# A decoder layer in fp32: SyncE's queue takes the context loads and residual stores, both ends of attention are rebuilt, and the orders of all engines are laid out anew

## The edit

SyncE now issues, in each turn, a context load, the self transpose, a residual store and the cross transpose; the context of the first two batches is loaded at the start. The cross weights come already transposed from the host, so the kernel no longer turns them. The preparation of the self weights is put inside the engines' lists, ahead of the stages that use them, and small tables are loaded on ScalarE's queue. Constants are made in another order and by other engines. At the far end, the small groups scatter two batches in a turn; the first expert's weights are loaded during attention, into buffers that lie where `x_all` is, once those batches are stored; they are split there, and the first expert's rows are loaded before the block change. The orders of PE, ACT, DVE, POOL and SP are all new.

```diff
+PRELOADED = 2
...
 
 
 PE_ORDER = order_of("""
-    c4.rows_b a1.project_v a2.weigh c4.turn_max_b c3.project_v c4.columns_b a2.turn_back a1.rows_a c4.weigh
-    a2.turn_o a1.turn_max_a c4.turn_back a2.project_out c4.turn_o a1.columns_a c3.rows_a a0.turn_x r5.turn
-    c4.project_out c3.turn_max_a r5.logits a1.rows_b c3.columns_a c2.turn_x r6.rank a0.project_qk
-    a1.turn_max_b c2.project_qk a1.columns_b
+    r7.rank a1.project_qk a2.turn_max_b c3.project_qk a2.columns_b c4.rows_b a1.project_v a2.weigh
+    c4.turn_max_b c3.project_v c4.columns_b a2.turn_back a1.rows_a c4.weigh a2.turn_o a1.turn_max_a
+    c4.turn_back a2.project_out c4.turn_o a1.columns_a c3.rows_a r5.turn a0.turn_x c4.project_out
+    c3.turn_max_a r5.logits a1.rows_b c3.columns_a c2.turn_x
 """)
 ACT_ORDER = order_of("""
-    c5.exp_a r8.gate a2.split_qk c8.keep a3.exp_b a2.split_v c4.split_qk a3.take_o c5.exp_b c4.split_v
-    c3.split_ctx c5.take_o a3.turned_o c2.load c5.turned_o a2.exp_a r6.turned a1.split_x c3.split_x
+    a2.split_x r8.gate c4.split_x c5.exp_a a2.split_qk a3.exp_b a2.split_v c4.split_qk a3.take_o c5.exp_b
+    c3.split_ctx c4.split_v c5.take_o a3.turned_o c5.turned_o a2.exp_a r6.turned
 """)
 DVE_ORDER = order_of("""
-    a1.norm_aggr c5.turned_max_b r7.which_float c4.split_qk a0.norm_stats r8.limit a3.invert r7.one_hot
-    r7.chosen a3.normalize r8.place a2.max_a r6.norm_apply a2.turned_max_a c5.invert c5.normalize r7.total
-    a1.norm_apply a3.residual c3.norm_stats c3.norm_aggr c4.max_a c3.norm_apply c4.turned_max_a c5.residual
-    r6.logits a1.split_x r6.top a2.max_b r6.which r7.ranks c3.split_x r5.norm_stats r5.norm_aggr
-    a2.turned_max_b r7.rank_of a1.split_qk c3.rotate c4.max_b
+    c6.residual r8.total a2.split_x r7.logits r7.top a3.max_b r7.which r8.ranks c4.split_x a3.turned_max_b
+    r6.norm_stats r6.norm_aggr a2.split_qk c4.rotate c5.max_b c5.turned_max_b r8.rank_of r8.limit r8.place
+    a1.norm_apply r7.which_float r7.one_hot r7.chosen c4.split_qk a3.invert a3.normalize a2.max_a
+    a0.norm_stats a2.turned_max_a r6.norm_apply c5.invert a0.norm_aggr c5.normalize a3.residual c3.norm_stats
+    c3.norm_aggr c4.max_a c3.norm_apply c4.turned_max_a
 """)
 POOL_ORDER = order_of("""
-    r6.gap a0.norm r5.norm c2.split_ctx c2.norm r7.scatter r6.gates c2.rotate
+    c4.rotate c3.split_ctx r6.norm r8.scatter c3.norm r7.gates a0.norm r6.gap
 """)
 SP_ORDER = order_of("""
-    c5.turn a2.turn
+    c2.load a1.turn c7.keep c3.turn
 """)
 MAX_LAG = max(lag for order in (PE_ORDER, ACT_ORDER, DVE_ORDER, POOL_ORDER, SP_ORDER) for _, lag, _ in order)
 
 
 GROUPED = ("gap", "gate", "gates", "which_float", "one_hot", "chosen", "total", "rank", "ranks", "rank_of", "limit", "place")
+
+
+def scattered_in(i):
+
+    g = GROUP_OF[i]
+    k = i - GROUP_END[g] - 1 + GROUPS[g]
+    return GROUP_END[g] + (k if GROUPS[g] == GROUPS[0] else k // 2)
 
...
+        def load_weights(sp, i):
             s_w1, s_w2, s_b1, s_b2 = loaded
-            sp.dma_start(w1_raw, W1[0].rearrange("(j c) n -> c j n", c=P)).then_inc(s_w1, 16)
-            sp.dma_start(b1_rows[:], b1.rearrange("e (m p) -> (e m) p", p=P)).then_inc(s_b1, 16)
-            sp.dma_start(w2_raw, W2[0].rearrange("(m c) n -> c m n", c=P)).then_inc(s_w2, 16)
-            sp.dma_start(b2_t[:], b2.rearrange("(a e) d -> a e d", a=1).broadcast_to([P, EXPERTS, DIM])).then_inc(s_b2, 16)
+            if i == 0:
+                sp.dma_start(w1_raw, W1[0].rearrange("(j c) n -> c j n", c=P)).then_inc(s_w1, 16)
+                sp.dma_start(b1_rows[:], b1.rearrange("e (m p) -> (e m) p", p=P)).then_inc(s_b1, 16)
+            elif i == 1:
+                sp.dma_start(w2_raw, W2[0].rearrange("(m c) n -> c m n", c=P)).then_inc(s_w2, 16)
+            else:
+                sp.dma_start(b2_t[:], b2.rearrange("(a e) d -> a e d", a=1).broadcast_to([P, EXPERTS, DIM])).then_inc(s_b2, 16)
+
+        def load_rows(sp):
+            for h in range(2):
+                start = h * (CAP // 2)
+                sp.dma_start(expert_rows[h][:], xg[start:start + CAP // 2, :].rearrange("(t p) d -> p t d", p=P)).then_inc(s_rows[h], 16)
+
+        def act_first(a, s_kept):
+            a.wait_ge(loaded[0], 16)
+            a.wait_ge(s_kept[0], 16 * 8)
+            a.activation(flat[0], w1_raw.rearrange("p j n -> p (j n)"), ACT.Copy).then_inc(split[0], 1)
+
+        def act_second(a, s_kept, s_b1T, b1_turned):
+            a.wait_ge(loaded[1], 16)
+            a.wait_ge(s_kept[2], 16 * 8)
+            a.activation(flat[2], w2_raw.rearrange("p m n -> p (m n)"), ACT.Copy).then_inc(split[2], 1)
+            a.wait_ge(s_b1T, 1)
+            a.activation(b1_t[:], b1_turned, ACT.Copy).then_inc(s_b1t, 1)
+
+        def dve_first(d, s_kept):
+            d.wait_ge(split[0], 1)
+            d.wait_ge(s_kept[1], 16 * 8)
+            d.tensor_tensor(flat[1], w1_raw.rearrange("p j n -> p (j n)"), flat[0].bitcast(F32), ALU.subtract).then_inc(split[1], 1)
+
+        def pe_first(pe, bank, s_b1T):
+            pe.wait_ge(loaded[2], 16)
+            n = EXPERTS * HIDDEN // P
+            pe.transpose(bank[:, 0:n], b1_rows[:], ident[0:n, 0:n]).then_inc(s_b1T, 1)
...
-            def load():
-                reuse(e, v["ctx_lo"], b - 1)
-                if b > 1:
-                    e.wait_ge(s_ctx[b % 2], 16 * (b // 2))
-                e.dma_start(ctx_now[:, b % 2], ctx[b]).then_inc(s_ctx[b % 2], 16)
-
-            def keep():
-                after(e, v["x_out"], b)
-                e.dma_start(out[b * SEQ:(b + 1) * SEQ, :], xb(b)).then_inc(s_kept, 16)
...
+            def load():
+                if b < PRELOADED:
+                    return
+                reuse(e, v["ctx_lo"], b - 1)
+                if b > 1:
+                    e.wait_ge(s_ctx[b % 2], 16 * (b // 2))
+                e.dma_start(ctx_now[:, b % 2], ctx[b]).then_inc(s_ctx[b % 2], 16)
+
+            def keep():
+                after(e, v["x_out"], b)
+                e.dma_start(out[b * SEQ:(b + 1) * SEQ, :], xb(b)).then_inc(s_kept[b // 8], 16)
...
-            sp.dma_start(x_all[:, 0:1, :], x[0:1].rearrange("b s d -> s b d")).then_inc(s_first, 16)
+            load_x(sp, 0)
             for i, w in enumerate((*w_self, *w_cross)):
-                sp.dma_start(w_raw[i], w.rearrange("(j o) c -> o j c", o=P)).then_inc(s_w[i], 16)
-            for i, w in enumerate(b_self):
-                sp.dma_start(bias_raw[:, i, :], w.rearrange("(a d) -> a d", a=1).broadcast_to([2, DIM])).then_inc(s_bias, 16)
-            sp.dma_start(cos_t[:], rope_cos).then_inc(s_const, 16)
-            sp.dma_start(sin_t[:], rope_sin).then_inc(s_const, 16)
-            sp.dma_start(wr_t[:], Wr.rearrange("(j c) e -> c j e", c=P)).then_inc(s_const, 16)
-            sp.dma_start(br_t[:], br.rearrange("(a e) -> a e", a=1).broadcast_to([P, EXPERTS])).then_inc(s_const, 16)
-            sp.dma_start(x_all[:, 1:, :], x[1:].rearrange("b s d -> s b d")).then_inc(s_rest, 16)
+                if i < 4:
+                    sp.dma_start(w_raw[i], w.rearrange("(j o) c -> o j c", o=P)).then_inc(s_w[i], 16)
+                elif i < 7:
+                    sp.dma_start(w_raw[i], w).then_inc(s_w[i], 16)
+                else:
+                    sp.dma_start(w_out["c"], w).then_inc(s_w[i], 16)
+            for b in range(PRELOADED):
+                sp.dma_start(ctx_now[:, b % 2], ctx[b]).then_inc(s_ctx[b % 2], 16)
+            load_x(sp, 1)
             sp.wait_ge(s_zeros, 1)
             for i in range(EXPERTS):
-                sp.dma_start(xg[i * CAP:(i + 1) * CAP, :].rearrange("(p r) d -> p (r d)", p=P),
-                             empty[:].rearrange("p r d -> p (r d)")).then_inc(s_zero, 16)
-
-            turns(sp, SP_ORDER, sp_layer, None)
-            sp.wait_ge(s_wT, 8)
-            load_first(sp)
-            sp.wait_ge(s_kept, 16 * BATCH)
+                zero_rows(sp, i)
+            turns(sp, SP_ORDER, sp_layer, None, ahead={("c", "keep", 24 + 2 * i): [lambda i=i: load_weights(sp, i)] for i in range(3)})
+            for g, m in enumerate(GROUPS):
+                sp.wait_ge(s_scat[g], m * TOPK * 16)
+            load_rows(sp)
+            for k in s_kept:
+                sp.wait_ge(k, 16 * 8)
...
+            def high(k):
+                e.wait_ge(s_wT, k + 1)
+                dst = w_out["a"] if k == 3 else w_hi["a"][:, :, k, :]
+                e.activation(dst, banks4["c"][:, k, :].rearrange("p (j o) -> p j o", j=KT), ACT.Copy).then_inc(s_whi, 1)
+
+            def cross_high():
+                for k in range(3):
+                    e.wait_ge(s_w[4 + k], 16)
+                    e.activation(w_hi["c"][:, :, k, :], w_raw[4 + k], ACT.Copy).then_inc(s_chi, 1)
+
+            ahead = {("a", "split_qk", 0): [lambda: high(0), lambda: high(1)], ("a", "split_v", 0): [lambda: high(2), cross_high],
+                     ("a", "take_o", 0): [lambda: high(3)],
+                     ("r", "turned", 30): [lambda: act_first(e, s_kept)]}
```

(195 more changed lines are left out.)

103 lines of the change are left out of this document (40 added, 63 removed).

## What the kernel has to compute

```python
x = x + self_attention(layernorm(x))          # fake_quant(wq, wk, wv, wp), biases
x = x + cross_attention(layernorm(x), ctx)    # Wq, Wk, Wv, Wo; apply_rope on q and k
xn = layernorm(x)                             # 4096 tokens
topv, topi = top_k(xn @ Wr + br, 2); gates = softmax(topv)
# each expert takes its first 1024 tokens, in token order
h = gelu(einsum('ecd,edh->ech', xn[buf], W1) + b1)     # 256 -> 1024
out = einsum('ech,ehd->ecd', h, W2) + b2               # 1024 -> 256
x = x + scatter_add(out * gate)
```

## Baseline

| | |
|---|---|
| median of 3 runs | 1080.35 us (1074.98 to 1081.56) |
| the profiled execution | 1077.96 us, span 1075.0 us |
| TensorE busy | 930.8 us, 87% |
| VectorE, ScalarE, GpSimd busy | 707.0, 484.2, 430.5 us |
| x load, one issue | 3968 KB |
| rows filled at the start | 8 issues of 1040 KB |
| expert weights, each matrix | 1024 KB, 8.1 us to landing |
| transposing DMAs between 300 and 408 us | 4.3 to 4.5 us to landing |

### Profiler output for the unedited kernel

How to read it: one execution, slowest core, us unless ns; L and a number is a source line. 1 busy time by engine, 2 the same in 40 slices (tenths; PEclk the granted TensorE clock), 3 DMA queues, 4 the chain that set the end, 5 groups by cost and what they waited for, 6 DMA issues and landing times. The chain is left out here.

```text
span 1075.0 us, 25548 instructions
## 1 busy us (share of the span) xinstructions
PE 930.8 (87%) x9797; PEld 776.6 (72%) x9797; DVE 707.0 (66%) x1878; ACT 484.2 (45%) x835; POOL 430.5 (40%) x598
## 2 busy tenths in 40 slices
PE   2379899998999899999998642999999999999996
PEld 2256777777777677777776421888888889898886
DVE  7247788887888778888887521656555555546553
ACT  2134555555555555656555211443434433334342
POOL 4011213233335334434433552427354454545372
PEclk8589999999999999999999755999999999999999
DMA  9723525444354444535444511316060605244232
GB/s 312 284 56 60 89 56 95 76 80 99 91 105 94 87 95 95 103 78 104 89 84 73 172 46 48 111 28 157 1 157 5 152 10 147 39 117 104 53 36 24
DMA packets 182067, 99.72 MB, mean 93 GB/s; under 512 B 137587, under 2 KB 176824, under 8 KB 180817
## 3 DMA queue, kind: packets, MB, share of 16 engines
q1 hardware_dynamic: 160464, 75.30, 29.7%
q0 software_dynamic: 12288, 14.69, 7.8%
q10 hardware_dynamic: 9216, 8.39, 2.4%
HBM read 37.41 MB, written 29.62 MB: 62 GB/s over the span
## 5 line engine op out<-in xcount | busy, mean ns | idle before, releaser
L1027 PE MATMUL o_bank<-w_hi,g_hi 128*128 128x256 f32 x512 | 150.6, 294 | 11.3 <-DVE g_lo L1135 11.3
L1055 ACT ACTIVATE act_out<-h_bank,b_now 128x512 f32<-128x512 f32 x128 | 87.3, 689 | 151.9 <-PE h_bank L1010 135.2
L1027 PE MATMUL o_bank<-w_hi,g_lo 128*128 128x256 f32 x512 | 146.3, 286 | 0.0
L1027 PE MATMUL o_bank<-w_lo,g_hi 128*128 128x256 f32 x512 | 146.2, 286 | 0.0
L1096 POOL TENSOR_TENSOR w_lo<-w_raw,w_hi 128x2048 fp32r<-128x2048 f32 x15 | 69.1, 4607 | 142.5 <-ACT w_hi L1068 79.5
L1133 DVE CAST g_hi<-act_out 128x512 fp32r<-128x512 f32 x128 | 87.2, 681 | 49.7 <-ACT act_out L1055 49.5
L1107 POOL DMA_INDIRECT out<-yw,token x64 | 104.7, 1636 | 16.3 <-issue 16.1
L1027 PEld LDWEIGHTS o_bank<-w_hi,g_hi 128*128 128x128 f32 x512 | 98.6, 193 | 16.3 <-DVE g_lo L1135 16.2
L1158 DVE TENSOR_TENSOR y<-o_bank,b_t 128x256 f32<-128x256 f32 x64 | 27.2, 425 | 118.2 <-PE o_bank L1027 118.0
L1010 PE MATMUL h_bank<-xT_hi,w_hi 128*128 128x512 f32 x256 | 101.9, 398 | 2.6 <-issue 2.6
L718 POOL TENSOR_TENSOR rot<-rope 128x512 f32<-128x512 f32 x32 | 40.7, 1272 | 152.7 <-DVE rope L587 152.7
(11 more groups left out here) (206 smaller groups left out, 2350.5 us busy)
## 6 DMA issues: line engine op xcount, KB each, us to landing
w_raw<-in_L_ffn_W SPq DMA_DIRECT2D x16, 1024.0 KB, 8.1
expert_rows<-r_xn SPq DMA_DIRECT2D x8, 1040.0 KB, 17.5
rows<-expert_rows SPq DMA_DIRECT2D x16, 520.0 KB, 4.3
ctx_now<-in_ctx ACTq DMA_DIRECT2D x32, 128.0 KB, 2.7
out<-x_all ACTq DMA_DIRECT2D x32, 128.0 KB, 1.7
x_all<-in_x SPq DMA_DIRECT2D x1, 3968.0 KB, 16.1
expert_rows<-r_xn,r_sidx POOLq DMA_INDIRECT x64, 2.5
b_t<-in_L_ffn_b SPq DMA_DIRECT2D x1, 1024.0 KB, 10.7
```

The costliest lines, as they stand in the source:

```text
L1027: mm = pe.matmul(o_bank[r % 2][:, 0:DIM], l[:, m, r * P:(r + 1) * P], w[:, m, :], start=k == 0, stop=k == 3 * MT - 1)
L1055: a.activation(act_out[m % 2][:], h_bank[m % 4][:], ACT.Gelu, bias=b1_now[:, m:m + 1]).then_inc(gelu_s, 1)
```

## A guess before measuring

It took TensorE to set the pace in the middle of attention, busy 100.43 of 108 us, leaving at most 7.6 us. Sum: 4 + 2 + 9 + 4 - 4 = 15 us less, 1065 us, range 1046 to 1081.

## On the chip

Faster: a run takes 1.3% less time than it did.

| | before | after |
|---|---|---|
| median of 3 runs | 1080.35 us | 1064.76 us (1061.54 to 1068.07) |
| ratio | | 0.9865, 95% interval 0.9834 to 0.9895 |
| the profiled execution | 1077.96 us, span 1075.0 us | 1068.07 us, span 1066.3 us |
| TensorE busy | 930.8 us | 931.0 us |
| data moved | 99.72 MB | 99.72 MB |

The change takes 15.6 us off, at the same work. The profiled execution after is the slowest of its three, so its span is only 8.7 us shorter.

The account below looks back on a forecast made before the run.

Parts of the forecast that it names:

- the 4 back: Seam: VectorE's 2.29 us split ahead of the last batch's normalization, and weight loads ahead of late transposes, cost 4 us.
- Paired scatters, 9 us: Seam: pairing leaves only the last one or two scatters behind the final indices, 9 us less.
- Rows and parts ahead of the block change, 4 us: Seam: loading the rows and splitting the parts ahead of the block change takes about 4 us more off.
- The head, 2 us: Start: projections some 15 us earlier, but first scores move only by SyncE's saved issues, 2 us.
- New orders, 4 us over the 32 batches: Middle of attention: better engine orders save 4 us in all over 32 batches; the least sure term.
- The way to a slower kernel: Attention: loads and stores queued ahead of transposes cost 32 turns 1 us each, giving 1097 us; slower by over 1% 0.10.

Follow-up runs that it names:

- the repeated changed one: The changed kernel run once more with nothing altered, as the mark for the other follow-up runs; 1064.94 us, 0.9877 of the kernel before.

## Review

### Why the prediction was right, and where its steps were not

**The main cause: the seam between attention and the experts.** The seam is the stretch from the last self transpose (the last transposing DMA of self attention that SyncE issues) to the first hidden product of the first expert. The last cross transpose, the same for cross attention, lies inside it. The seam took 100.74 us before and 91.24 after. With only the seam put back (one scatter per batch and turn, the first expert loaded and split late) it took 100.01 us there and 1074.65 us in all, against 1064.94 for the changed kernel and 1078.97 for the one before in the same set: 9.7 of 14.0 us. The experts' stage holds a little of that as well: TensorE idles 18.3 to 18.5 us in it in the six traces with the new seam, 19.7 and 19.8 in the two with the old one. Most of the other 4.3 us stand, in the trace with the old seam, ahead of the fourth self transpose, which went out at 121.72 us for 124.97. The prediction put 9 of its 15 us at the seam (9 and 4, less 4), and its 1065 us met 1064.76. Inside the seam, by the traces of the kernel before and the repeated changed one:

| part of the seam | before | changed | saved | the prediction's term |
|---|---|---|---|---|
| last self transpose to last cross transpose | 37.41 | 35.64 | 1.8 | -1.7, what the 4 back leave beside the split |
| to the last scatter | 47.09 | 43.23 | 3.9 | 9, less 2.29 for the split |
| to the start of the second block | 8.01 | 8.01 | 0 | 0 |
| to the first hidden product | 8.23 | 4.55 | 3.7 | 4 |

The first two rows are read together: another trace with the new seam (two batches of x in the first load) has 37.54 and 41.14 us, and nearly the same sum, 78.7 for 78.9.

**Paired scatters, 9 us: too large.** With the pairing alone taken back, the last scatter fell 5.1 us further behind the last cross transpose (48.28 against 43.23), the seam took 97.00 us for 91.43, and the time rose by 3.2 us, with intervals that overlap. The step that failed is the count of late batches. The prediction read five batches from 640.24 us on and left one or two. The kernel before has four from there, whose scatters start at 640.24, 642.96, 645.62 and 650.20, and the changed one has two, at 639.35 and 643.98. Two paired batches must still wait for the indices of their group, and the gates of the last two groups stay in between. A batch's two scatters take GpSimd 2.7 us (642.96 to 645.62), so two fewer are worth 5.4 us by this estimate, near the 5.1 to 5.6 measured. The queue still runs for 15 us from the first late scatter (629.94) to the last (645.33).

**Rows and parts ahead of the block change, 4 us: right.** 8.23 us went to 4.55.

**4 us back for VectorE's split and the weight loads: half right.** The loads cost nothing that shows: up to the last cross transpose the changed kernel took 35.64 us for 37.41, and 37.54 in the trace with two batches of x in the first load. The split does cost, by a way that the prediction didn't have. It assumed that the split delays the last batch's normalization. It does: TensorE waits 4.42 us for that normalization, and 2.27 in the trace with the old seam. But the chain has slack: the last indices are written by 638.11 us, and GpSimd is busy with earlier work until it scatters at 639.35. What it delays is the scatter that runs beside it (timeline of the changed kernel):

```profile
629.53 2.28 DVE L200 TENSOR_TENSOR w_lo<-w_raw,w_hi 128x2048 fp32r<-128x2048 f32 x1
629.94 2.80 POOL L794 DMA_INDIRECT expert_rows<-r_xn,r_sidx  x1 [0.30 <-issue]
...
633.04 0.97 POOL L794 DMA_INDIRECT expert_rows<-r_xn,r_sidx  x1 [0.30 <-issue]
```

2.80 us for an issue that takes 1.0 to 1.1 elsewhere, on the queue that is on the path. With single scatters, the run with the split in attention had its last scatter 48.28 us behind the last cross transpose, the run without it 46.48: 1.8 us, which that one issue accounts for (2.96 us for 1.13). Measured from the last self transpose the two differ by only 0.7 us (84.45 and 83.72), so how much of the 1.8 reaches the end isn't settled.

**The head, 2 us: the reason right, two steps wrong.** The head is the start, up to the first scores. The prediction said that projections start 15 us earlier and that it brings little, as the transposing DMA stands behind the zeroing and the load of x. The projections started later, at 33.39 us for 31.75: VectorE stood 13.79 us for x ahead of the first batch's low part, and the transpose was issued at 38.65 us for 37.04. Nor did the scores come 2 us sooner; the first maximum ran at 48.39 for 47.48. That the transfers bind was shown by loading two batches of x at first: the transpose was issued at 24.77, the maximum ran at 48.42, and the time stayed (0.9862 of the time before, against 0.9877 for the changed kernel). The Trainium skill, "DMA: Bandwidth & Descriptors", section "Queues, rings and completion order", says that each DMA engine consumes the descriptors of a ring in order; the trace agrees: issued 13.9 us sooner, the transpose held SyncE for 20.92 us instead of 6.99, and its result was used no sooner. Yet by the fourth self transpose the new kernels are 1 to 3 us ahead (124.97 before, 121.7 to 123.7 in seven traces of new kernels, the one with the old orders among them). From 48 us to there TensorE's granted clock was 0.87 before and 0.90 to 1.00 in the seven, and it was busy 65.5 us for 61.7 to 63.8, so the clock may be part of it; no run separates it.

**New orders, 4 us over the 32 batches: not in the place, and the size isn't settled.** With the old orders put back the kernel took 1068.61 us, 3.7 us above the changed one, with intervals that overlap. But the 442 us between the fourth and the last self transpose did not change (442.07 before, 442.91 and 442.97 after, 441.72 with the old orders). The trace shows only 1.8 us of the orders' gain, in the seam; the other 1.9 us aren't settled.

**The way to a slower kernel, loads and stores delaying the transposes at 1 us a turn: not so.** With them back on ScalarE's queue the kernel took 1066.86 us against 1076.68 for the kernel before, a ratio of 0.9903, where the changed kernel had 0.9877. In its one trace the 28 turns between the fourth and the last self transpose took 437.14 us, 4.6 less than in the shortest of the traces with SyncE's queue, or 0.16 us a turn; the seam took 2.9 of it back. So a small toll may be there, about a sixth of what was feared, and whether it is the queue's stays open, as the kernel before took 442.07 us there with ScalarE's queue.

So the seam as the place of the gain was no luck, but that the total came out to the microsecond was: the errors cancelled. The scatters were overrated by about 4 us and what comes back by 2 to 4, the orders show 1.8 of their 4 us, and the 1 to 3 us of the head came behind its first scores.

### What to carry to other kernels

Look at the seam between two blocks first: here one queue (GpSimd's scatters) set it, and work of the next block that needed nothing of the last one moved ahead at a small price. Count in the trace how many items are left behind the last dependency before and after; that count gives the size. An earlier issue is worth nothing while the transfers ahead of it on its queue don't drain: issuing the first transpose 13.9 us sooner left the time the same. Whether it helps to put some of those bytes behind that transpose wasn't tried. When work is hoisted into idle time, look at which engine runs beside it, not only at the chain that it is inserted in.

### What the runs showed of the hardware

A VectorE subtraction with both inputs in SBUF, 2.28 us long, stretched the indirect DMA that GpSimd was issuing from about 1.05 us to 2.80, in five of the six traces that have the split in attention (2.96 with single scatters); with the split after the block change that issue took 1.13. In the sixth, with the old orders, it met a 128x1 addition of GpSimd instead, which takes 0.19 us by the median of 40, and the scatter behind it took 1.06 (timeline of that run):

```profile
629.56 2.29 DVE L200 TENSOR_TENSOR w_lo<-w_raw,w_hi 128x2048 fp32r<-128x2048 f32 x1
629.72 2.18 POOL L79 TENSOR_TENSOR pool_spare<-pool_spare 128x1 f32<-128x1 f32 x1 [0.20 <-DVE r_sidx L740]
```

The Trainium skill, "SBUF — State Buffer", section "SBUF: two separate sides", says that VectorE and GpSimd share one pair of ports, that a VectorE operation with two SBUF inputs holds it for its whole length against a GpSimd operation that reads SBUF if it started first, and that the other then waits. The trace agrees with that: the addition ended 0.05 us after the subtraction, and in the changed kernel the scatter ended 0.93 us after it, about the length of one undisturbed issue.

The block change cost 8.0 us from the issue of the last scatter to the first instruction behind it in all eight traces, whatever was loaded ahead. What in it takes the time isn't shown.

The experts' stage, whose instructions are the same but for the first expert, took 402.7 to 408.6 us in the eight traces, and differed by 5.7 us between two traces of one kernel. In the six traces with the new seam (402.7 to 408.4 us) TensorE's idle time in it is the same, 18.3 to 18.5 us, and what differs is its busy time for the same 2424 matmuls (384.2 to 390.0 us) and, with it, the granted clock. These rows are the stage in the view of windows, in the first trace of the changed kernel and in the repeated one (columns: us; busy us and instructions of TensorE, its weight loads, VectorE, ScalarE and GpSimd; granted clock; DMA share; GB/s):

```profile
657.89:1066.30 408.41, 390.01 (x2424) 350.46 (x2424) 221.94 (x414) 158.11 (x237) 190.53 (x143) 0.97 0.33 75
```

```profile
656.60:1059.30 402.70, 384.22 (x2424) 344.54 (x2424) 221.66 (x414) 158.10 (x237) 191.51 (x143) 0.98 0.34 76
```

Why one execution was granted more than another isn't shown. A single trace can't resolve an effect of that size in the whole span; by stages it can.
